# One-hot sums on TensorE for the last batch's expert results, pauses on GpSimd, and new instruction orders

### What is the reference?

```python
def reference(x, ...):
    x = x + attention(layernorm(x), wq, wk, wv, wo, head_dirs, scale)   # causal softmax, rank-one score bias
    xf = layernorm(x).reshape(N, C)                                     # N = 4096, C = 128
    shared = gelu(xf @ Wfc_s + bfc_s) @ Wproj_s + bproj_s               # hidden width 512
    probs = softmax(xf @ Wr)                                            # 8 experts
    topk_p, topk_i = top_k(probs, 2)
    topk_p = topk_p / topk_p.sum(-1)
    gate = zeros(N, 8).at[arange(N)[:, None], topk_i].add(topk_p)
    routed = sum(gate[:, e] * (gelu(xf @ Wfc[e] + bfc[e]) @ Wproj[e] + bproj[e]) for e in range(8))
    return x + shared + routed
```

### Which lines change?

For batch 7 the result rows are no longer stored to HBM and fetched back. VectorE makes diagonal matrices of the row numbers and of the weights of the batch's tokens (DG), TensorE multiplies them by ones, so that every partition holds all 512 row numbers and weights (RB, 16 matmuls), and ScalarE copies these out of PSUM (RE). For each of the group's 15 blocks VectorE makes two 128x512 matrices that hold a token's weight where the token's row is that partition's row of the block, else zero (SB), and TensorE multiplies them with the block's results, eight 128x128x128 float32 matmuls a block, all added up in one PSUM bank (CM). Two VectorE additions take the bank into the batch (CB.7). The stores of that group's results and the batch's eight fetches are gone.

GpSimd does one power of a 128x8 tile (a pause) ahead of each pair of fetches and ahead of each pair of sendings of batches 5 to 7, and waits for its end. All five orders are new lists; at the end batch 7 is summed ahead of batch 6.

```diff
@@ -57,193 +57,197 @@
...
-    XT.1.10@7 HB.1.18@5 HB.1.19@6 HB.1.20@7 XT.1.11@5 YB.1.18@6 HB.1.21@7 YB.1.19@6 HB.1.22@5 XT.2.0@6
-    YB.1.20@7 XT.2.1@6 HB.2.0@5 YB.1.21@7 YB.1.22@6 HB.2.1@6 HB.2.2@7 YB.2.0@6 XT.2.2@5 YB.2.1@6 HB.2.3@6
-    XT.2.3@7 HB.2.4@7 YB.2.2@6 YB.2.3@6 HB.2.5@7 XT.2.4@6 HB.2.6@5 YB.2.4@6 HB.2.7@7 YB.2.5@6 XT.2.5@5
-    HB.2.8@4 YB.2.6@7 YB.2.7@7 HB.2.9@6 XT.2.6@7 YB.2.8@6 YB.2.9@6 HB.2.10@7 HB.2.11@5 XT.2.7@6 YB.2.10@6
-    HB.2.12@7 YB.2.11@6 HB.2.13@5 YB.2.12@6 HB.2.14@7 YB.2.13@6 YB.2.14@7
...
+    RK.7.0@6 XT.1.8@4 CT.2.0@5 HB.1.14@7 YB.1.12@6 YB.1.13@6 HB.1.15@7 XT.1.9@4 HB.1.16@7 YB.1.14@5
+    HB.1.17@6 YB.1.15@5 XT.1.10@7 RB.7.3@4 YB.1.16@6 RB.7.2@7 YB.1.17@6 RB.7.1@7 RB.7.0@5 HB.1.18@6
+    HB.1.19@7 XT.1.11@6 YB.1.18@7 HB.1.20@6 YB.1.19@7 HB.1.21@5 YB.1.20@6 HB.1.22@7 YB.1.21@6 XT.2.0@5
+    YB.1.22@7 HB.2.0@6 HB.2.1@7 YB.2.0@6 XT.2.1@7 YB.2.1@6 HB.2.2@7 CM.2.0@6 HB.2.3@5 CM.2.1@6 Y.7.0@7
+    Y.7.1@7 XT.2.2@5 Y.7.2@7 YB.2.2@4 Y.7.3@7 YB.2.3@4 HB.2.4@7 CM.2.2@6 XT.2.3@5 CM.2.3@6 HB.2.5@7 HB.2.6@5
+    XT.2.4@4 YB.2.4@7 YB.2.5@7 HB.2.7@5 CM.2.4@6 XT.2.5@7 CM.2.5@6 YB.2.6@5 HB.2.8@7 YB.2.7@5 HB.2.9@4
+    HB.2.10@7 CM.2.6@6 YB.2.8@5 CM.2.7@6 HB.2.11@7 YB.2.9@5 XT.2.6@4 YB.2.10@7 CM.2.8@6 YB.2.11@7 CM.2.9@6
+    XT.2.7@5 HB.2.12@4 CM.2.10@6 HB.2.13@7 CM.2.11@6 HB.2.14@5 YB.2.12@7 YB.2.13@7 YB.2.14@5 CM.2.12@6
+    CM.2.13@6 CM.2.14@6
...
-    YE.2.3 XV.2.6 CB.5.0 YE.2.4 XV.2.7 YE.2.5 CB.5.1 SL.7.0 YE.2.6 YE.2.7 CB.6.0 CB.6.1 CB.7.0 CB.7.1
...
+    RC.7.0 XV.1.8 TB.2.0 CB.2.1 XV.1.9 SL.4.0 SL.7.0 YE.1.6 DG.7.0 YE.1.7 XV.1.10 YE.1.8 SB.2.0 SB.2.2
+    XV.1.11 SB.2.1 YE.1.9 YE.1.10 XV.2.0 YE.1.11 CB.3.0 XV.2.1 YE.2.0 SB.2.3 SB.2.4 SL.5.0 CB.3.1 XV.2.2
+    SA.7.0 YE.2.1 SB.2.5 XV.2.3 SB.2.6 CB.4.0 XV.2.4 YE.2.2 SB.2.7 XV.2.5 SB.2.8 CB.4.1 YE.2.3 SL.6.0 SB.2.9
+    SB.2.10 YE.2.4 XV.2.6 CB.5.0 SB.2.11 YE.2.5 XV.2.7 SB.2.12 SB.2.13 SB.2.14 YE.2.6 YE.2.7 CB.5.1 CB.7.0
+    CB.7.1 CB.6.0 CB.6.1
...
-    GA.5.0 GA.5.1 GA.5.2 GA.5.3 GA.6.0 GA.6.1 GA.6.2 GA.7.0 GA.6.3 GA.7.1 GA.7.2 GA.7.3
...
+    GA.5.0 GA.5.1 GA.5.2 GA.6.0 GA.5.3 GA.6.1 GA.6.2 GA.6.3
...
-    WC.2.13 OU.4.1 OU.5.0 YS.2.4 WC.2.14 YS.2.5 OU.5.1 YS.2.6 YS.2.7 OU.6.0 OU.6.1 OU.7.0 OU.7.1
...
+    OU.3.1 WC.2.8 WC.2.9 XB.2.5 XB.2.6 OU.4.0 WC.2.10 WC.2.11 XB.2.7 OU.4.1 WC.2.12 WC.2.13 WC.2.14 OU.5.0
+    OU.5.1 OU.7.0 OU.7.1 OU.6.0 OU.6.1
...
-MORE = {"Y": NT, "YB": 2}
+
+LAST, LASTB = len(GROUPS) - 1, B - 1
+NSUM = 3
+
+
...
-        ys = [dram(f"ys{g}", (NBLK[g] * P, C)) for g in range(len(GROUPS))]
+        ys = [dram(f"ys{g}", (NBLK[g] * P, C)) for g in range(LAST)]
...
+        idle = sb("idle", [P, 2 * NT])
...
+        block_row = sb("block_row", [P, NBLK[LAST]])
+        compact = sb("compact", [P, 2, NT])
+
+
+
+        spare = probs[:, 0].rearrange("p r w -> p (r w)")
+
+        onesf = xn[:, 0, :]
+        token_rows = spare[:, 0:4 * T].rearrange("p (n t) -> p n t", n=4)
+        diagonals = spare[:, 4 * T:8 * T].rearrange("p (n i c) -> p n i c", n=4, i=NT)
+        sums = spare[:, 4 * T:4 * T + 2 * NSUM * T].rearrange("p (n k t) -> p n k t", n=NSUM, k=2)
...
+            def pause():
+
+                link(pool.tensor_tensor(idle[:], half[:].unsqueeze(1).to_broadcast([P, 2, NT]),
+                                        half[:].unsqueeze(1).to_broadcast([P, 2, NT]), ALU.pow))
+
             def send_rows(b, i):
 
                 g = GROUP_OF[b]
+                if b >= 5:
+                    pause()
                 pool.wait_ge(rows_ready, nth("RC", b))
                 pool.wait_ge(x2n_ready, nth("N2", b))
...
             def get_rows(b, i):
 
                 g = GROUP_OF[b]
+                pause()
                 pairs = pairs_up_to(g + 1, 0)
                 for k in range(NY):
                     pool.wait_ge(y_stored[k], 16 * ((pairs + NY - 1 - k) // NY))
...
+            def evacuate_rows(n):
+                act.wait_ge(spread_done, nth("RB", LASTB, n))
+                copy(token_rows[:, n, :], one(PLACE["RB", LASTB, n])).then_inc(token_rows_ready, 1)
...
+                if b == LASTB:
+                    dve.tensor_tensor(compact[:], row_f[:, b], from_f[:], ALU.subtract).then_inc(from_ready, 1)
+                    return
 
                 if b >= 2:
                     for h in range(2):
                         dve.wait_ge(got_rows[h], 16 * NT * (b - 1))
                 dve.tensor_tensor(from_row[:, b % 2], row_f[:, b], from_f[:], ALU.subtract).then_inc(from_ready, 1)
+
+            def spread_diagonals():
+
+                dve.wait_ge(from_ready, nth("SL", LASTB))
+                dve.wait_ge(pv_done, nth("PV", LASTB, 2))
+                dve.wait_ge(xn_turned, nth("T1", LASTB))
+                dve.memset(onesf, 1.0)
+                eye = ident[:].unsqueeze(1).to_broadcast([P, NT, P])
+                for k in range(2):
+                    dve.tensor_tensor(diagonals[:, k], eye, bc(compact[:, k], P), ALU.mult)
+                for k in range(2):
+                    ins = dve.tensor_tensor(diagonals[:, 2 + k], eye, bc(wtop[:, LASTB, :, k], P), ALU.mult)
+                ins.then_inc(diag_ready, 1)
+
+            def make_sums(s):
+
+                dve.wait_ge(token_rows_ready, after("RE", LASTB, range(4)))
+                if s >= NSUM:
+                    dve.wait_ge(summed, nth("CM", LAST, s - NSUM))
+                for k in range(2):
+                    ins = dve.scalar_tensor_tensor(sums[:, s % NSUM, k, :], token_rows[:, k, :], block_row[:, s:s + 1],
+                                                   token_rows[:, 2 + k, :], ALU.is_equal, ALU.mult)
+                ins.then_inc(sums_ready, 1)
+
+            def combine_summed(h):
+                dve.wait_ge(summed, nth("CM", LAST, NBLK[LAST] - 1))
+                dve.wait_ge(acc_ready, nth("SA", LASTB))
+                at = slice(NT // 2 * h, NT // 2 * h + NT // 2)
+                dve.tensor_tensor(acc[:, LASTB, at], one(PLACE["CM", LAST, 0]).rearrange("p (i c) -> p i c", i=NT)[:, at],
+                                  acc[:, LASTB, at], ALU.add).then_inc(out_ready, 1)
 
             def evacuate_block_x(g, p):
                 k = pairs_up_to(g, p)
@@ -1136,7 +1208,11 @@
                 dve.wait_ge(yblk_done, after("YB", g, range(2 * p, 2 * p + n)))
                 if k >= NY:
...
 
-                    dve.wait_ge(y_stored[k % NY], 16 * (k // NY))
+                    pg, pp = pair_at(k - NY)
+                    if pg == LAST:
+                        dve.wait_ge(summed, after("CM", pg, range(2 * pp, 2 * pp + in_pair(pg, pp))))
+                    else:
+                        dve.wait_ge(y_stored[k % NY], 16 * (k // NY))
...
+            def spread_rows(n, place):
+
+                pe.wait_ge(diag_ready, 1)
+                for i in range(NT):
+                    ins = mm(one(place)[:, P * i:P * i + P], onesf, diagonals[:, n, i, :], start=True, stop=True)
+                ins.then_inc(spread_done, 1)
+
+            def add_up(g, s, place):
+                k = pairs_up_to(g, s // 2)
+                pe.wait_ge(sums_ready, nth("SB", g, s))
+                pe.wait_ge(yblk_ready, nth("YE", g, s // 2))
+                for i in range(NT):
+                    for k2 in range(2):
+                        ins = mm(one(place)[:, C * i:C * i + C], sums[:, s % NSUM, k2, P * i:P * i + P], yblk[:, k % NY, s % 2, :],
+                                 start=(s == 0 and i == 0 and k2 == 0), stop=(s == NBLK[g] - 1 and k2 == 1), skip_group_check=True)
+                ins.then_inc(summed, 1)
 
...
```

More of the change, by code:

```diff
@@ L135 @@
-    HB.2.12@7 YB.2.11@6 HB.2.13@5 YB.2.12@6 HB.2.14@7 YB.2.13@6 YB.2.14@7
+    T1.0.0@6 QKV.0.0@6 QKV.0.1@7 BT.0.0@5 T1.1.0@6 TQ.0.0@6 TK.0.0@7 TK.0.1@5 TQ.0.1@6 QKV.1.1@7 QKV.1.0@6
+    T1.2.0@5 M.0.4@0 M.0.6@2 M.0.0@4 M.0.1@0 M.0.2@4 M.0.3@0 M.0.7@4 M.0.10@0 TK.1.0@6 M.0.5@7 M.0.9@2
+    TQ.1.0@6 M.0.11@7 TK.1.1@5 QKV.2.0@4 M.0.8@0 TM.0.0@6 TQ.1.1@5 M.0.12@2 M.0.13@0 E.0.5@6 QKV.2.1@5
+    E.0.0@2 E.0.1@0 M.1.5@6 M.0.17@7 E.0.4@0 T1.3.0@4 E.0.2@2 TM.0.1@6 E.0.3@0 M.0.23@7 E.0.9@2 M.1.11@6
+    E.0.11@4 E.0.6@0 M.0.16@2 M.0.14@4 PV.0.0@6 M.0.15@0 E.0.7@2 TP.0.0@6 E.0.10@4 E.0.8@0 M.1.8@2 TK.2.0@6
@@ new lines @@
+    M.0.18@4 TM.0.2@7 M.0.19@0 M.0.22@2 M.0.20@4 E.0.17@6 PV.0.1@7 M.0.21@0 TK.2.1@6 TP.0.1@7 M.1.0@4
+    M.1.1@2 E.0.12@0 M.1.17@6 TM.0.3@7 E.0.13@0 E.0.16@4 E.0.23@7 E.0.19@0 M.1.4@2 E.0.18@4 M.1.23@6
+    E.0.22@0 M.1.2@2 E.0.20@4 TQ.2.0@6 E.0.21@0 M.1.3@2 M.1.6@4 M.1.7@0 M.1.10@2 PV.0.3@6 M.1.9@4 E.0.14@0
+    TP.0.3@6 E.0.15@2 TQ.2.1@7 TM.1.0@5 M.1.12@0 M.1.13@2 TM.1.1@6 M.1.16@4 PV.0.2@7 E.1.7@0 E.1.10@2
+    TP.0.2@6 E.1.6@4 E.1.9@0 M.2.5@6 TO.0.0@7 E.1.0@2 M.1.14@4 E.1.11@6 PJ.0.0@7 E.1.8@2 E.1.1@4 M.1.15@0
@@ new lines @@
+    E.1.5@6 M.2.11@7 E.1.4@2 E.1.3@4 PV.1.1@7 E.1.2@0 M.2.3@2 TM.1.2@6 M.1.18@4 M.1.19@0 T2.0.0@7 M.1.22@2
+    TP.1.1@6 RL.0.0@7 H.0.3@5 H.0.1@6 H.0.2@7 M.1.21@0 H.0.0@5 M.1.20@2 PV.1.0@6 RK.0.0@7 Y.0.0@5 TM.1.3@6
```

(93 more changed lines are left out.)

242 lines of the change are left out of this document (76 added, 166 removed).

### Where does the old version spend its time?

The page is one execution under the profiler, slowest core; times in us unless marked ns, Lnnn a source line. Parts: engine busy times, 40 slices in busy tenths (PEclk is TensorE's granted clock), DMA queues, the critical chain, the costliest instruction groups (busy, mean ns, idle before and its releaser), DMA issues.

```text
span 656.3 us, 15540 instructions
## 1 busy us (share of the span) xinstructions
PE 574.3 (87%) x5117; PEld 431.3 (66%) x5166; DVE 409.5 (62%) x1135; ACT 401.8 (61%) x723; POOL 329.4 (50%) x441
## 2 busy tenths in 40 slices
...
GB/s 178 33 239 18 224 93 173 23 84 157 186 164 61 80 33 2 17 33 19 17 249 50 185 257 275 199 245 230 213 259 293 78 170 236 291 279 283 274 192 60
DMA packets 64734, 100.99 MB, mean 154 GB/s; under 512 B 9276, under 2 KB 50016, under 8 KB 64224
## 3 DMA queue, kind: packets, MB, share of 16 engines
...
q0 software_dynamic: 4096, 8.40, 4.1%
...
HBM read 83.89 MB, written 32.79 MB: 178 GB/s over the span
## 4 chain that ended last, share of the span: by engine, by line
PE 58%; DVE 20%; issue 9%; ACT 7%; DMA 3%; POOL 2%; SPq 1%; POOLq 0%; DVEq 0%; ACTq 0%
DVE negmax L1001 11%; PE banks L1386 10%; PE banks L1307 9%; PE banks L1394 9%; PE banks L1289 6%; PE banks L1228 6%; PE banks L1277 5%; PE banks L1369 4%; PE banks L1364 3%; ACT probs L867 3%; PE banks L1279 2%; ACT hblk L905 2%; DMA got<-ys,from_row 1%; DVE stats L952 1%; PE banks L1247 1%
## 5 line engine op out<-in xcount | busy, mean ns | idle before, releaser
L1001 DVE TENSOR_REDUCE negmax<-banks 128x2 f32<-128x768 f32 (+3 forms) x192 | 193.1, 1039 | 43.7 <-PE banks L1279 42.9
L867 ACT ACTIVATE probs<-banks 128x1024 f32<-128x1024 f32 (+2 forms) x192 | 156.9, 894 | 33.7 <-PE banks L1289 33.1
L743 POOL TENSOR_SCALAR_AFFINE_SELECT probs<-probs 128x512 f32<-128x512 f32 x128 | 79.9, 639 | 129.3 <-ACT probs L867 128.5
L905 ACT ACTIVATE hblk<-banks,wcur 128x128 f32<-128x128 f32 x340 | 95.6, 375 | 76.8 <-PE banks L1386 76.4
L1277 PE MATMUL banks<-kpad,qst 128*128 128x384 bf16 (+3 forms) x486 | 111.2, 301 | 11.5 <-issue 5.9
L767 POOL DMA_INDIRECT xs<-x2n,row x64 | 63.2, 987 | 94.8 <-DVE row L1085 70.1
L1386 PE MATMUL banks<-xblkT,wcur 128*128 128x128 f32 x680 | 93.4, 281 | 13.8 <-issue 7.8
L1279 PE MATMUL banks<-future,identb 128*128 128x128 bf16 x512 | 96.9, 222 | 2.6 <-DVE negmax L1001 0.9
L1386 PEld LDWEIGHTS banks<-xblkT,wcur 128*128 128x128 f32 x680 | 83.4, 193 | 22.7 <-issue 12.0
L1394 PE MATMUL banks<-wcur,hblk 128*128 128x128 f32 x680 | 91.7, 280 | 2.8 <-ACT hblk L905 2.3
L1289 PE MATMUL banks<-qmst,kpad 128*128 128x256 bf16 (+3 forms) x489 | 87.1, 298 | 5.8 <-DVE negmax L1001 2.6
...
...
## 6 DMA issues: line engine op xcount, KB each, us to landing
...
```

What stands on the lines that cost most here:

```text
L743: pool.affine_select(out=v, in_=v, compare_op=ALU.is_ge, fill=0.0, base=0, pattern=[[0, R], [1, P]], channel_multiplier=-1).then_inc(maske ...
L867: nc.scalar.activation(probs[:, g % 2, heads[0]:heads[-1] + 1, PCOL[tiles]:PCOL[tiles] + P * tiles], unit_view(PLACE["E", b, n], tiles), A ...
L905: ins = nc.scalar.activation(hblk[:, k % 3, q, :], one(PLACE["HB", g, s])[:, P * q:P * q + P], ACT.Gelu_apprx_tanh, bias=wcur[:, k % NW, 2 ...
L1001: dve.tensor_reduce(negmax[:, g, tiles - 1, heads[0]:heads[-1] + 1], unit_view(PLACE["M", b, n], tiles), AX.X, ALU.max, negate=True).then_ ...
```

### How long did it take before?

| | before |
|---|---|
| time, median of 3 runs | 661.84 us (661.32 to 663.26) |
| the profiled execution's own time | 658.03 us |
| span of the profile | 656.3 us |
| TensorE matmul busy | 574.3 us (87%) |
| VectorE busy | 409.5 us (62%) |
| ScalarE busy | 401.8 us (61%) |
| GpSimd busy | 329.4 us (50%) |
| mean granted TensorE clock | 0.975 |
| HBM traffic over the span | 178 GB/s |
| chain that ended last, by engine | PE 58%, DVE 20%, issue 9%, ACT 7%, DMA 3%, POOL 2% |

### What did the forecast say?

The end was bound by TensorE until 634.4 us, then the way through HBM. TensorE's end near 653 us plus additions and store gave about 660 us, 4 us longer; 6 us credited left 2 us gain: likeliest 659.5 us, range 649 to 669.

### What happened to the run time?

New time over old: 1.0091, so slower.

| | before | after |
|---|---|---|
| time, median of 10 runs | 660.63 us (658.86 to 663.26) | 666.02 us (665.06 to 670.72) |
| the profiled execution's own time | 658.03 us | 665.15 us |
| span of the profile | 656.3 us | 663.4 us |
| TensorE matmul busy | 574.3 us | 597.6 us |
| VectorE busy | 409.5 us | 434.7 us |

The change made the kernel slower: ratio of after to before 1.0091, 95% interval 1.0065 to 1.0117, some 6 us.

The account below looks back on a forecast made before the run.

Parts of the forecast that it names:

- the 2 us that were forecast: Whole kernel: 4 us longer from the new work, against 6 us of credits, leaves a gain of 2 us.
- The step that failed: At GpSimd's fetches and sendings: the pauses, a little over 1 us each, lie where GpSimd idles.
- The price of the sums on TensorE: On TensorE: 15 x 8 matmuls, 1.79 us per eight, 27 us; with 3.6 us for spreading row numbers, 30.5 us.
- the 653 us that I had: TensorE's end: 634.4 us before, plus 30.5 us of added matmuls, less about 12 us fitting into idle time.
- The credit of 6 us for orders, traffic and clock: Traffic some 5 us, clock in 580 to 600 up to 1.5 us, orders unpriced; put at 6 us together.
- My other terms: TensorE's end near 653 us, then additions and the store: about 660 us, 4 us longer than before.
- The end behind TensorE: After TensorE's end: two additions of batch 7 (0.7 us), eight of batch 6 (2.8 us), the store (3.6 us).
- The strongest way to the other side: Nothing returns from traffic or orders, sums find no idle time, blocks need 1.8 us more: 668 us; chance slower 0.38.

### Why was the prediction wrong?

The prediction was a small gain, 659.5 us where the kernel before had 661.8 us in three runs; over ten runs each the kernel became slower, 666.0 us against 660.6 us, which still lies in the range of 649 to 669 us. **The main cause is the pauses on GpSimd: with them taken out and all else of the change kept, the kernel took 658.9 us, ratio to before 0.9974 (0.9948 to 1.0001) instead of 1.0091 (1.0065 to 1.0117).** By these ratios they cost some 7.7 us, and without them the change comes to 1.7 us less than before, near the 2 us that were forecast, in an interval that just includes no change.

- *The step that failed: "The pauses, a little over 1 us each, lie where GpSimd idles", by which they were counted at nothing.* Both halves were off. The power of a 128x8 tile takes 1.7 us, where I had taken the 1.05 us of a 128x4 tile, so a pair of fetches takes 4.3 us instead of 2.5 us. And GpSimd's idle time before was waiting for someone else's event, which doesn't mean that a delay behind that event is free. From 580 to 600 us GpSimd was busy 8.0 us before and 17.5 us after.
- *Where the pauses came onto the path.* At batch 7's sendings: they ended at 581.2 us instead of 572.9 us, the last group's first rows were loaded only then, the group's next weights stood behind that load in SyncE's queue, and TensorE waited. With the pauses left at the fetches only, the ratio was 1.0025 (1.0002 to 1.0047), so the 12 at the sendings cost about 4.4 us and the 28 at the fetches about 3.4 us, each give or take some 2 us. At the fetches: VectorE waited 5.1 us for fetched rows at 534 us, and TensorE 2.3 us behind VectorE; and a pause of 1.68 us stood in the last chain of the kernel.
- *The price of the sums on TensorE was right, and was not the cause.* I had 1.79 us for eight matmuls, and a block's sum took 1.79 us of the last chain. That TensorE ended at 654.4 us, near the 653 us that I had, is luck: the pauses put the end 6.3 us later, and without them it was 648.1 us. With half of the sums' matmuls left out and the pauses kept, TensorE ended 7.8 us earlier, but the ratio fell only to 1.0027 (0.9989 to 1.0065), because GpSimd's paced fetches held the end.
- *The credit of 6 us for orders, traffic and clock was an allowance, not a sum from rows.* My other terms gave 4 us longer, so the forecast of a gain rested on it. For the kernel without pauses the total came out about right. Of its parts only one is known: the new orders alone, with batch 7 through HBM and no pauses, gave 0.9973 (0.9945 to 1.0000), 1.8 us. Since the orders with the sums gave 0.9974, the sums' own cost and what less traffic and a faster clock gave back came to nothing together; no run takes these apart. The granted clock in 580 to 600 us did rise, from 0.91 to 1.00, but with the pauses TensorE got no more done there, 124 matmuls in the profile's count against 123; without them it was 166.
- *The end behind TensorE.* I had 7 us for it, with batch 6 ready to be summed. It took 9.0 us (654.4 to 663.4 us), one pause among them, and without pauses 7.1 us (648.1 to 655.2 us): the forecast figure, but by luck, for batch 6 was not ready. Its last fetches waited for the buffer that batch 5's last sum frees, and that sum stood in VectorE's list behind the last results of the blocks. With no pauses and the sums of batches 5 and 6 moved up the kernel took 655.0 us, ratio 0.9902 (0.9865 to 0.9939). So there was a gain to be had at the end, and the list gave it away: batch 6 was left on the way through HBM in batch 7's place. No run moved these sums up in a kernel that keeps batch 7 on that way, so how much of this gain needs the sums on TensorE isn't shown.
- *The strongest way to the other side* that I named, 668 us by sums that find no idle time and orders that bring nothing, came near the time by the wrong cause.

The Trainium skill, on the page "DMA: Bandwidth & Descriptors", section "SWDGE vs HWDGE vs iDMA", says that for a DMA issued from GpSimd a core of that engine works out the descriptors in software. This case's trace agrees: GpSimd shows each fetch of 128 rows as 0.95 us of its own work. What is put between the fetches delays them: with a pause of 1.7 us ahead of each pair, pairs that follow each other without other waits start 4.3 us apart instead of 2.5 us.

What stays open: what the pauses were to protect. No run showed a stretch that they made faster; they were not tried one by one, nor at other lengths.
